# A graph network on one core: half of the edge sort moved beside the first layer's gather

**Trace summary.** The page is one execution under the profiler, slowest core; times in us unless marked ns, Lnnn a source line. Parts: engine busy times, 40 slices in busy tenths (PEclk is TensorE's granted clock), DMA queues, the critical chain, the costliest instruction groups (busy, mean ns, idle before and its releaser), DMA issues. The chain is left out here.

```text
span 6034.6 us, 79428 instructions
## 1 busy us (share of the span) xinstructions
PE 4425.4 (73%) x17851; PEld 2987.7 (50%) x17852; DVE 3389.5 (56%) x8334; ACT 2350.6 (39%) x6701; POOL 2586.3 (43%) x2713
## 2 busy tenths in 40 slices
PE   0799957676766977677766968855777777595799
PEld 0334434444444444444443445634555555495798
DVE  6898864444443554444443667456888887612222
ACT  0555633444443134444432212234555555243333
POOL 0000027777777047777775000007777777002211
PEclk9999978988887988898987989886666666797899
DMA  1000023334334123344334000024555555200110
GB/s 53 0 1 1 22 87 106 106 105 106 106 105 100 41 84 106 106 102 109 105 106 81 0 5 0 9 75 142 152 147 148 150 147 142 70 0 29 43 34 32
DMA packets 215303, 462.22 MB, mean 77 GB/s; under 512 B 66541, under 2 KB 112612, under 8 KB 214818
## 3 DMA queue, kind: packets, MB, share of 16 engines
q0 software_dynamic: 129840, 360.73, 22.4%
q1 hardware_dynamic: 85106, 97.77, 5.0%
HBM read 421.06 MB, written 37.90 MB: 76 GB/s over the span
## 5 line engine op out<-in xcount | busy, mean ns | idle before, releaser
L877 POOL DMA_INDIRECT sum_rows<-z_rows,row_of x1760 | 1664.3, 946 | 784.8 <-issue 334.2
L1498 POOL DMA_INDIRECT ge_rows<-h_rows,row x832 | 810.1, 974 | 1040.3 <-POOLq L824 787.0
L927 PE MATMUL banks<-sum_rows,sum_place 128*128 128x257 f32 x1760 | 584.3, 460 | 688.1 <-DMA sum_rows<-z_rows,row_of 469.6
L927 PEld LDWEIGHTS banks<-sum_rows,sum_place 128*128 128x128 f32 x1760 | 342.7, 215 | 937.3 <-DMA sum_rows<-z_rows,row_of 497.7
L906 ACT ACTIVATE sum_place<-iota_row,local_key 128x128 f32<-128x128 f32 x1760 | 536.2, 387 | 585.1 <-PE bank L927 585.1
L895 DVE TENSOR_TENSOR A<-banks,A 128x257 f32 x880 | 374.7, 426 | 653.6 <-PE banks L927 524.5
L416 PE MATMUL bank<-to_chunk,to_slot 128*128 128x440 f32 x1568 | 603.3, 541 | 116.9 <-ACT to_slot L385 105.4
L1555 PE MATMUL bank<-ge_rows,ge_place 128*128 128x264 f32 x1664 | 648.7, 548 | 6.3 <-DVE acc L1762 4.5
L927 PE MATMUL bank<-sum_rows,sum_place 128*128 128x257 f32 x1760 | 590.9, 463 | 1.3 <-DVE A L895 0.6
L895 DVE TENSOR_TENSOR A<-bank,A 128x257 f32 x880 | 374.7, 426 | 232.4 <-PE bank L927 115.0
L416 PEld LDWEIGHTS bank<-to_chunk,to_slot 128*128 128x128 f32 x1568 | 291.6, 191 | 426.7 <-issue 228.8
(11 more groups left out here) (398 smaller groups left out, 6571.7 us busy)
## 6 DMA issues: line engine op xcount, KB each, us to landing
sum_rows<-z_rows,row_of POOLq DMA_INDIRECT x1760, 2.7
ge_key_row<-key_rows SPq DMA_DIRECT2D x52, 512.0 KB
ge_tables<-run_tables SPq DMA_DIRECT2D x416, 32.0 KB
ge_rows<-h_rows,row POOLq DMA_INDIRECT x832
wd<-in_L_ffn_Wd SPq DMA_DIRECT2D x8, 1024.0 KB
ex_rows<-routed_rows SPq DMA_DIRECT2D x56, 130.5 KB, 2.1
h_rows<-ga_new SPq DMA_DIRECT2D x50, 136.0 KB, 1.7
z_rows<-Z SPq DMA_DIRECT2D x2, 3200.0 KB, 10.9
```

The source lines that it names most:

```text
L877: pool.indirect_dma_start(out=ring_rows[:, slot, 0:D], out_offset=None, in_=g["z_rows"][layer][:, :], in_offset=bass.IndirectOffsetOnAxis( ...
L927: pe.matmul(sums[k % 4][:, 0:D + 1], place[:, half % SLOTS, k, :], ring_rows[:, n % (QUADS * QUAD), :], start=True, stop=True).then_inc(su ...
L1498: pool.indirect_dma_start(out=rows[:, u % RING, k, :], out_offset=None, in_=h_rows[:, :], in_offset=bass.IndirectOffsetOnAxis(ap=row_of[:, ...
```

**Old kernel.**

| what | value |
|---|---|
| median of 3 runs (lowest to highest) | 6035.34 us (6032.13 to 6035.54) |
| the profiled execution: its own time / its span | 6036.44 us / 6034.6 us |
| busy share of the span: TensorE, VectorE, ScalarE, GpSimd | 73%, 56%, 39%, 43% |
| mean granted TensorE clock | 0.859 of full speed |
| first / last sort matmul (line 416) starts | 186.3 / 806.2 us |
| first / last gather (line 877, both layers) starts | 858.5 / 3271.6 us |

**Computes.**

```python
# x: 6250 nodes x 256; src, dst: 100000 edges, sorted by dst
z = layernorm(x)
for l in range(2):                          # first network, the one the change touches
    weights = softmax(z @ envW[l] + envb[l])
    agg = scatter_mean(z[dst], src)         # the mean of z over each node's edges
    out = einsum('nd,kdo->nko', concat([agg, z]), W[l]) + z[:, None, :]
    z = relu(einsum('nk,nko->no', weights, out))
x = x + z
x = x + slice_attention(layernorm(x))
x = x + graph_attention(layernorm(x), src, dst)
x = x + routed_network(layernorm(x))
```

**Patch.** The sorting step, with its buffers, becomes `edge_sorter`. Only the first half is sorted ahead of the tables. The steps of the second half are run inside the first layer's gather, one per gather step from step 8 (VectorE) and 11 (TensorE) on, and its lists are unpacked at step 408; the gather of step 440 waits for them. In that layer the mixture's tiles come one after each 8 steps of the second 440. The row statistics move into the loop of the first half; the count by destination stands by itself behind it. Z is now X: rows are normalised in place, and the last part of the mixture fetches x again, four tiles ahead.

```diff
-        g["Z"] = sb("Z", [P, NT, D], ctx=c1)
+        g["Z"] = g["X"]
         g["mix"] = sb("mix", [P, NT, K0], ctx=c1)
+        g["sorter"] = edge_sorter(g, c1)
...
-                    run_block(nc, gather_sum(g, c4, layer, own["by_tile"]))
+                    run_block(nc, gather_sum(g, c4, layer, own["by_tile"], g["sorter"]["beside"] if layer == 0 else None))
...
+def edge_sorter(g, c):
...
+    BEHIND, PE_BEHIND, UNPACK_AT = 8, 11, 408
+    def to_chunks(dve, n):
+        q, j = n // PCOLS, n % PCOLS
+        wait_from(dve, placed, n - GROUP + 1)
+        dve.tensor_scalar(to_chunk[:, n % GROUP, :], step_row[:, :], chunk_of[:, q, j:j + 1], value[:, n:n + 1], ALU.is_equal,
+                          ALU.mult).then_inc(chunks_made, 1)
+    def unpack(dve, q):
+        ch = Chain(dve, own, q * 2)
+        dve.wait_ge(placed, (q + 1) * PCOLS)
+        ch.link(dve.tensor_scalar(sorted_i[:, 0, :], sort_banks[q][:, 0:PSTEPS], PADVALUE, None, ALU.add))
+        dve.tensor_scalar(sorted_i[:, 1, :], sorted_i[:, 0, :], 13, None, ALU.logical_shift_right).then_inc(unpacked, 1)
+        ch.link(dve.tensor_scalar(sorted_i[:, 0, :], sorted_i[:, 0, :], 8191, None, ALU.bitwise_and))
+        dve.tensor_copy(g["row_of"][:, q, :], sorted_i[:, 0, :]).then_inc(unpacked, 1)
+        dve.wait_ge(unpacked, q * 3 + 2)
+        dve.tensor_scalar(g["local_key"][:, q, :], sorted_i[:, 1, :], -1.0, None, ALU.mult).then_inc(unpacked, 1)
+    def slots(act, n):
+        q, k = n // (PCOLS // GROUP), n % (PCOLS // GROUP)
+        act.wait_ge(located, 2 * q + 1)
+        wait_from(act, placed, (n - LAPS + 1) * GROUP)
+        for i in range(GROUP):
+            act.activation(to_slot[:, n % LAPS, i, :], iota_row[:, :], ACT.Abs, bias=less_slot[:, q, k * GROUP + i:k * GROUP + i + 1]).then_inc(slot_far, 1)
+        act.wait_ge(slot_far, (n + 1) * GROUP)
+        act.activation(to_slot[:, n % LAPS, :, :], to_slot[:, n % LAPS, :, :], ACT.Relu, bias=ones[:, 0:1], scale=-1.0).then_inc(slots_made, 1)
+    def place(pe, n):
+        q, j = n // PCOLS, n % PCOLS
+        if j % GROUP == 0:
+            pe.wait_ge(slots_made, n // GROUP + 1)
+        pe.wait_ge(chunks_made, n + 1)
+        pe.matmul(sort_banks[q][:, 0:PSTEPS], to_slot[:, n // GROUP % LAPS, n % GROUP, :], to_chunk[:, n % GROUP, :],
+                  start=(j == 0), stop=(j == PCOLS - 1)).then_inc(placed, 1)
+    def vector_beside(dve, step):
+        if 0 <= step - BEHIND < PCOLS:
+            to_chunks(dve, PCOLS + step - BEHIND)
+        if step == UNPACK_AT:
+            unpack(dve, 1)
+    def tensor_beside(pe, step):
+        if 0 <= step - PE_BEHIND < PCOLS:
+            place(pe, PCOLS + step - PE_BEHIND)
+    def scalar_beside(act, half):
+        if half < PCOLS // GROUP:
+            slots(act, PCOLS // GROUP + half)
...
             locate(0)
+            dve.wait_ge(g["x_loaded"], 32)
             for j in range(PCOLS):
-                to_chunks(0, j)
+                so["to_chunks"](dve, j)
+                if j % 7 == 3 and j < 7 * NT:
+                    measure_row(dve, j // 7)
+                if j == 7 * NT + 2:
+                    shift_rows()
                 if j % FIRST_COUNT == 0 and j < FIRST_COUNT * (NT - 1):
...
+            for b in range(NT):
+                count_dst(b)
             locate(1)
-            dve.wait_ge(g["x_loaded"], 32)
-            for j in range(PCOLS):
-                to_chunks(1, j)
-                if j == GROUP:
-                    unpack(0)
-                if j % 3 == 0 and j < 3 * NT:
-                    measure_row(dve, j // 3)
-                if j == 3 * NT:
-                    shift_rows()
-                if FIRST_DST <= j < FIRST_DST + 4 * NT and j % 4 == 0:
-                    count_dst((j - FIRST_DST) // 4)
-                if j == FIRST_DST + 4 * NT + 8:
-                    dst_borders()
-            unpack(1)
+            dst_borders()
+            so["unpack"](dve, 0)
...
+            for n in range(PCOLS // so["GROUP"]):
+                so["slots"](act, n)
+                if n == 44:
+                    norm_scalar(act)
+            act.wait_ge(shifted, 1)
+            for t in range(NT):
...
-            groups = PCOLS // GROUP
-            for n in range(groups + 18):
-                slots(n)
-            norm_scalar(act)
-            for n in range(groups + 18, groups + 24):
-                slots(n)
-            act.wait_ge(shifted, 1)
-            for n in range(groups + 24, PARTS * groups):
-                slots(n)
-                normalise((n - groups - 24) * 2)
-                normalise((n - groups - 24) * 2 + 1)
...
             totals(0)
-            for q in range(PARTS):
-                for j in range(PCOLS):
-                    n = q * PCOLS + j
-                    if j % GROUP == 0:
-                        pe.wait_ge(slots_made, n // GROUP + 1)
-                    pe.wait_ge(chunks_made, n + 1)
-                    pe.matmul(sort_banks[q][:, 0:PSTEPS], to_slot[:, n // GROUP % LAPS, n % GROUP, :], to_chunk[:, n % GROUP, :],
-                              start=(j == 0), stop=(j == PCOLS - 1)).then_inc(placed, 1)
-                    if q == 0 and j == FIRST_RANK - 8:
-                        totals(1)
-                    if q == 1 and j == FIRST_DST + 4 * NT:
-                        totals(PARTS)
+            for j in range(PCOLS):
+                so["place"](pe, j)
+                if j == FIRST_RANK - 8:
+                    totals(1)
+            totals(PARTS)
...
+    last_part = not own_part and layer == 1
+    if last_part:
+        x_in = sb(pre + "x_in", [P, 4, D], F32, c)
+        x_at = [sem(pre + f"x_at{u}") for u in range(4)]
...
+        if last_part:
+            for t in range(LASTT + 1):
+                rows = P if t < LASTT else NREST
+                wait_from(sp, mixed, t - 3 + MIXED_AHEAD if t >= 4 else 0)
+                sp.dma_start(x_in[0:rows, t % 4, :], g["x"][t * P:t * P + rows, :]).then_inc(x_at[t % 4], 16)
...
-        elif not own_part:
-            dve.scalar_tensor_tensor(out=row(X, t), in0=z, scalar=0.0, in1=row(X, t), op0=ALU.max, op1=ALU.add).then_inc(mixed, 1)
+        elif last_part:
+            if not isinstance(t, int) or t <= LASTT:
+                wait_from(dve, x_at[slot], (lap + 1) * 16)
+            dve.scalar_tensor_tensor(out=row(X, t), in0=z, scalar=0.0, in1=x_in[:, slot, :], op0=ALU.max, op1=ALU.add).then_inc(mixed, 1)
...
     def tile_beside(name, eng, half):
-        if beside is not None and half % 2 == 0 and half // 2 < NT:
-            beside[name](eng, half // 2)
+        if sorter is not None:
+            t = half - PSTEPS // HALF
+        else:
+            t = half // 2 if half % 2 == 0 else -1
+        if 0 <= t < NT:
...
         for n in range(PARTS * PSTEPS):
+            if sorter is not None and n == PSTEPS:
+                pool.wait_ge(sorter["unpacked"], 3 * PARTS)
...
                 dve.tensor_tensor(here, sums[k % 4][:, 0:D + 1], here, ALU.add).then_inc(adds, 1)
+                if sorter is not None:
+                    sorter["vector"](dve, n)
...
             if half + 2 < HALVES:
+                if sorter is not None and half + 2 == PSTEPS // HALF:
+                    act.wait_ge(sorter["unpacked"], 3 * PARTS)
                 put_places(half + 2)
+            if sorter is not None:
+                sorter["scalar"](act, half)
...
                 pe.matmul(sums[k % 4][:, 0:D + 1], place[:, half % SLOTS, k, :], ring_rows[:, n % (QUADS * QUAD), :],
                           start=True, stop=True).then_inc(summed, 1)
+                if sorter is not None:
+                    sorter["tensor"](pe, n)
             tile_beside("tensor", pe, half)
```

More of the change, by code:

```diff
@@ L141, in graph_mixture @@
                     own = mixture(g, c4, layer, "own", narrow=True)
-                    run_block(nc, gather_sum(g, c4, layer, own["by_tile"]))
+                    run_block(nc, gather_sum(g, c4, layer, own["by_tile"], g["sorter"]["beside"] if layer == 0 else None))
                 with ExitStack() as c4:
                     run_block(nc, mixture(g, c4, layer, "agg"))
+def edge_sorter(g, c):
+    sb, sem, ps, iota_row, ones = g["sb"], g["sem"], g["ps"], g["iota_row"], g["ones"]
+    GROUP, LAPS = 8, 3
+    step_row = sb("step_row", [P, PSTEPS], F32, c)
+    value = sb("value", [P, COLS], F32, c)
+    less_slot = sb("less_slot", [P, PARTS, PCOLS], F32, c)
+    chunk_of = sb("chunk_of", [P, PARTS, PCOLS], F32, c)
+    to_slot = sb("to_slot", [P, LAPS, GROUP, P], F32, c)
+    to_chunk = sb("to_chunk", [P, GROUP, PSTEPS], F32, c)
+    sorted_i = sb("sorted_i", [P, 2, PSTEPS], I32, c)
+    located, slot_far, slots_made, chunks_made, placed, unpacked, own = (
+        sem("so_" + n) for n in ("located", "slot_far", "slots_made", "chunks_made", "placed", "unpacked", "own"))
+    sort_banks = ps[4:4 + PARTS]
+    BEHIND, PE_BEHIND, UNPACK_AT = 8, 11, 408
[39 more added lines that the diff above has]
+            slots(act, PCOLS // GROUP + half)
```

(62 more changed lines are left out.)

**Forecast.** The prediction took TensorE to bound the sort and GpSimd the first layer's gather, with room on TensorE there. Its sum was 6035 - 229 + 10 + 20 = 5836 us; it stated 5838 us, range 5805 to 5890.

**After the run.** Run time went down by 3.9%.

| | before | after |
|---|---|---|
| median of 3 runs (lowest to highest), us | 6035.34 (6032.13 to 6035.54) | 5797.50 (5795.74 to 5797.65) |
| profiled execution: its time / its span, us | 6036.44 / 6034.6 | 5797.50 / 5795.7 |
| busy share: TensorE, VectorE, ScalarE, GpSimd | 73%, 56%, 39%, 43% | 75%, 58%, 40%, 45% |
| mean granted TensorE clock | 0.859 | 0.862 |

The ratio of the times is 0.9607 (95% interval 0.9585 to 0.9628): 238 us faster.

The account below looks back on a forecast made before the run.

Parts of the forecast that it names:

- GpSimd would stay the limit: Layer one's first 440 gather steps: TensorE needs 1.18 us and VectorE 1.13 a step against GpSimd's 1.25, so GpSimd barely paces.
- crowding would cost 10 + 20 us: First layer's gather: 10 us for stalls in the first 440 steps, 20 us for mixture tiles of 10.3 to 10.5 us.
- 229 us would come off ahead of the tables: Ahead of the tables: some 298 us of sorting leave; about 57 of counting by destination and 12 of row statistics stay.
- the second fetch of x would hide: Last part of the mixture: x, fetched again four tiles ahead, adds no time.
- The way to a slower end: Crowded gather steps: TensorE's clock falls to half, 2.36 us a step, 435 us more, ending near 6270; slower given 0.03.

**Why the prediction was wrong in size and right in mechanism.**

The forecast was 5838 us (its terms add up to 5836) in a range of 5805 to 5890; 5797.5 is 40 us below the one and 7.5 below the other. Two terms of the sum were mis-sized: what the crowded gather costs was put 26 us too high, and what comes off ahead of the tables 14 us too low. The main cause of the 238 us is the one it named: 392 sorting steps, in which TensorE was full, left the stretch ahead of the tables and went into a gather whose pace GpSimd sets. Put back ahead of the gather, with all else of the change kept, these steps took 296 us and the kernel 6091 us; beside the gather they lengthened it by 2.1 us. Normalising x in place and fetching it again, alone, measured a ratio of 0.9999, so that part gains no time itself.

**That GpSimd would stay the limit: right.** In the crowded steps, the 392 gather steps with a sorting step beside them, TensorE needs 1.17 us (predicted 1.18) and GpSimd 1.25, one fetch after another with 0.3 us between. With three of four fetches left out the steps fell to 1.17 us at a TensorE busy share of 100%; with one more matmul in each they rose to 1.60 us and the kernel to 5918 us. So the room is real and 0.08 us a step wide. The Trainium skill, "Perfetto Trace Analysis", section "DMA Instruction — SWDGE (GPSIMD)", says that the record of such a fetch ends when its descriptors are made, not when the data has moved; the trace agrees, with 0.95 us of record and a landing 2.7 us after issue.

**That crowding would cost 10 + 20 us: wrong, it was 2.1 + 2.0.** This is the main step that failed. The prediction added 10 us for stalls in the crowded steps and 20 us because a mixture tile (128 nodes of the mixture's own part) now falls on every 8 gather steps. With the sort put back ahead of the gather and the tiles left as close, the gather took 1117.2 us against 1115.2 before; with the sort beside it, 1119.3. The second layer's gather, which none of these runs changed, varies from 1117.1 to 1119.0 us between the traces, so neither cost stands clear of zero. The 10 us were an allowance with no row behind it. The 20 us came from a chain of 10.3 to 10.5 us for a tile with its 8 steps, against GpSimd's 10.0; the chain is shorter. With the fetches thinned out, most tiles came 9.54 to 9.56 us apart and the mean was 9.74, and the kernel after runs at that rate too where TensorE has rows waiting. Its timeline of TensorE, one tile:

```profile
1406.88 1.03 PE L969 MATMUL banks<-sum_rows,sum_place 128*128 128x257 f32 x4
1407.75 1.03 PE L969 MATMUL bank<-sum_rows,sum_place 128*128 128x257 f32 x4
1410.00 1.24 PE L969 MATMUL banks<-sum_rows,sum_place 128*128 128x257 f32 x4 [1.22 <-DVE A L933]
1411.16 1.32 PE L969 MATMUL bank<-sum_rows,sum_place 128*128 128x257 f32 x4
1412.32 0.38 PE L825 MATMUL bank<-ident,own_stage 128*128 128x128 f32 x2
1412.54 0.51 PE L836 MATMUL bank<-own_envw,own_zT 128*128 128x4 f32 x4
1412.91 3.68 PE L840 MATMUL bank<-own_W,own_zT 128*128 128x512 f32 x8
1416.42 1.03 PE L969 MATMUL banks<-sum_rows,sum_place 128*128 128x257 f32 x4
```

Its multiplying takes 4.1 us (1412.32 to 1416.42) where the prediction had 4.6, and its 8 steps 5.4 us (1406.88 to 1412.32), the wait for the banks (1.22 us) included. The 4.6 came by difference from TensorE's busy time over the whole gather; its own working, 754 less 528 over 50 tiles, gives 4.5. That is a mean over a gather in which the clock stood at 0.88. Taken one by one, the 50 tiles of the kernel before show 4.1 us each for the 30 in whose stretch the granted clock was 1.00, and 4.2 to 5.4 us for the other 20, where it was lower (5.4 at 0.76). One of the 30:

```profile
1396.39 0.38 PE L792 MATMUL bank<-ident,own_stage 128*128 128x128 f32 x2
...
1400.49 1.03 PE L927 MATMUL banks<-sum_rows,sum_place 128*128 128x257 f32 x4
```

In the kernel after 48 of the 50 take 4.1. Since their chain stays below GpSimd's 10.0 us, it costs nearly nothing; the room left is 0.26 us a tile on the mean, and no run tried to fill it.

**That 229 us would come off ahead of the tables: 14 too few.** The prediction took 298 us off and put 57 back for the count by destination and 12 for the row statistics. It was 243.0. The count by destination, left standing alone, took 47.5 us and not 57: the prediction added readings and waits to a busy time of 51.2 us, but the 50 counts start 0.95 us apart, readings included, less than their own 1.02 us. The Trainium skill, "Perfetto Trace Analysis", section "Optimizing Scalar/DVE Operations", says that the profiled time of such an instruction holds a part that overlaps with the next one; the trace agrees, by these 0.07 us. The statistics, and what closes them, cost 8.4 us and not 12. The rest is rounding of the borders.

**That the second fetch of x would hide: right.** From the layer's last part to the end the kernel differs by 0.8 us.

**The way to a slower end did not come.** It needed TensorE's clock to fall to half in the crowded steps, for 435 us more. It went the other way: 1.00 of full speed (the 2.4 GHz level) with TensorE 96% busy, where the same gather steps with nothing beside them ran at 0.75 with TensorE 56% busy, a mixture of the two levels. The Trainium skill, "TensorE: Matmul & The Clock Gate", section "Part 1: The HAM clock gate", says that this clock follows how busy the engine has been lately; these two rows agree.

**What to carry to other kernels.**

Look for the engine that paces a long stage, and count what the other engines need per step of it at their full rate: work from a stage bound by another engine fits into that gap nearly free of charge, up to its width (here 0.08 us of 1.25 a step was left, and 0.43 more cost 121 us over 392 steps). Allow for a stall only where a chain comes out longer than the pacing engine's step, and take the chain's parts from single passes in the timeline, at the clock the crowded stage will have, not from a mean over a stage with a varying clock. The spacing of starts, not the duration of a record, gives the cost of instructions in a row.

**What the runs showed of the hardware.**

The granted clock of TensorE rose with the work given to it: 0.75 in gather steps alone (56% busy), 0.88 over the gather with a mixture tile on every 16 steps, 1.00 with sorting steps beside it (96% busy). So adding 0.74 us of matmuls to a step made those already there faster (the gather's matmul records, in two groups over both layers, went from means of 460 and 463 ns to 441 and 435). VectorE's 0.5 us of sorting a step left GpSimd's fetches as they were, 946 ns by the median before and after.
